# Hybrid state-space block: every second state's scan input turned into PSUM by TensorE, C broadcast by DMA

### What does this kernel compute?

```python
x = x + mamba(layernorm(x))
x = x + ffn(layernorm(x))          # attention over heads within a token, 8 gated experts
x = x + linear_attention(layernorm(x))
x = x + ffn(layernorm(x))

# mamba
xi, z = split(x @ in_proj.T)                       # 256 + 256 channels
xc = silu(causal_conv4(xi) + conv_b)
dt_lo, B, C = split(xc @ x_proj.T, [8, 24])        # 16 states
dt = softplus(dt_lo @ dt_proj.T + dt_b);  A = -exp(A_log)
h_t = exp(dt_t * A) * h_{t-1} + dt_t * B_t * xc_t  # per channel and state, over the tokens
y_t = sum over states of h_t * C_t
y = (y + Dp * xc) * silu(z);  return y @ out_proj.T
```

### What was edited?

Of the 32 states of a core 15 are "turned": their scan input isn't made by VectorE. ScalarE keeps u and B with the tokens on the partitions (`bt`, `ut`: made once per sequence, by TensorE products and transposes and ScalarE copies), multiplies them per token tile (`bu`, four 128x256 activations), and TensorE transposes the eight 128x128 blocks into banks 0 and 1 (`but`), from where the scan reads. States that aren't turned keep `b`, `bx` and banks 2 and 3, so the two kinds alternate between two places. The rows of C go to a DRAM tensor and come back broadcast over the partitions by DMA, one state at a time, into one of 4 buffers; TensorE's `c` and ScalarE's `cc` go. For half 1 of sequence 0 the convolution is one product with the unweighted projection, a ScalarE scaling with bias, and three VectorE multiply-adds; the other halves get their bias by one float32 product, and the taps are multiplied by VectorE (half 0) and GpSimd (half 1). The splitting of the bias rows into bf16 parts is done once and later. Buffers for the parts of B are shared. The four lists are put in a new order; among others, VectorE takes `qk` of tiles 0, 1 and 3 in a0 instead of 1, and 6 gated experts of a0 instead of 1, and gives up `pv` of tile 3.

```diff
+C_SLOTS = 4
+TURNED = {0: (3, 5, 7, 9, 11, 13, 15), 1: (1, 3, 5, 7, 9, 11, 13, 15)}
...
 VECTOR_PLAN = """
-m0.norm m0.taps m0.rows:0 m0.rows_low:0 m0.rows:1 m0.weights m1.norm m0.rows_low:1 m0.xc:0 m0.xc:1 m0.z:0 m0.bc m0.s:0
-m0.s:1 m0.dt:0 m0.dt:1 m1.xc:0 m0.bc_low m1.xc:1 m0.z:1 m0.u:0 m0.u:1 m1.z:0 m0.bx:0 m0.scan:0 m1.z:1 m0.bx:1
-m0.scan:1 m0.bx:2 m1.bc m0.scan:2 m1.s:0 m0.bx:3 m0.scan:3 m1.dt:0 m0.bx:4 m0.scan:4 m0.bx:5 m1.s:1 m0.scan:5 m0.bx:6
-m0.scan:6 m1.u:0 m0.bx:7 m0.scan:7 m0.bx:8 m1.dt:1 m0.scan:8 m0.bx:9 m0.scan:9 m0.bx:10 m0.scan:10 m0.bx:11 m0.scan:11
...
+m0.norm m0.taps m1.norm m0.taps1 m0.weights m0.xc:0 m0.xc:1 m0.bc m0.z:0 m0.z:1 m0.bc_low m0.s:0 m0.s:1 m0.dt:0
+m0.dt:1 m1.xc:0 m0.u:0 m0.u:1 m0.bx:0 m0.rows m0.scan:0 m1.xc:1 m0.bx:1 m1.z:0 m0.scan:1 m0.bx:2 m1.z:1 m0.scan:2
+m0.scan:3 m1.s:0 m1.bc m0.bx:4 m1.dt:0 m1.s:1 m0.scan:4 m0.scan:5 m0.bx:6 m1.dt:1 m0.scan:6 m0.scan:7 m1.u:0 m1.u:1
+m0.bx:8 m0.scan:8 m0.scan:9 m0.bx:10 m0.scan:10 m0.scan:11 m0.bx:12 m0.scan:12 m0.scan:13 m0.bx:14 m0.scan:14
+m1.bc_low m0.scan:15 m1.bx:0 m1.scan:0 m1.scan:1 m0.gate m1.bx:2 m1.scan:2 a0.norm m1.scan:3 m1.bx:4 m1.scan:4
...
-        c_sb = sb("c_sb", [P, 2, TOK])
+        c_sb = sb("c_sb", [P, C_SLOTS, TOK])
+        b_u = sb("b_u", [P, 2, TILES, HALVES * P])
+        c_rows = nc.dram_tensor("c_rows", (BATCH, STATE, TOK), FP32, kind="Internal").ap()
...
-        b_bank, c_bank, bx_bank = 0, 1, 2
+        b_bank, bx_bank, turned_bank = 0, 2, 0
...
+        def b_bank_of(g):
+
+            return bx_bank + 1 if is_turned(g - 1) else b_bank
+
+        def input_of(g):
+
+            first = turned_bank if is_turned(g) else bx_bank
+            return bank[:, first:first + HALVES, :]
...
+        def multiply_taps(eng, h):
+
+            tap = conv_in_w.rearrange("p (t h d) -> p t h d", t=CONV, h=HALVES)[:, :, h, :]
+            return eng.tensor_tensor(tap, tap, in_w[:, None, P * h:P * h + P].broadcast_to([P, CONV, P]), ALU.mult)
...
             sp.dma_start(conv_in_w[:, :], conv_w_d.partition_broadcast(P)).then_inc(s_conv_w.sem, 16)
-            sp.dma_start(rows[:, :], rows_d).then_inc(s_rows.sem, 16)
-            for t, s in ((pick, pick_d), (middle, middle_d), (dt_w[96:96 + RANK + 1, :], dt_w_d)):
+            sp.dma_start(dt_w[96:96 + RANK + 1, :], dt_w_d).then_inc(s_dt_w.sem, 16)
+            for t, s in ((pick, pick_d), (middle, middle_d)):
                 sp.dma_start(t[:, :], s).then_inc(s_middle.sem, 16)
             load_x(1)
+            sp.dma_start(rows[:, :], rows_d).then_inc(s_rows.sem, 16)
             for t, s in ((late[:, :], late_d), (up_w[:, :, :], up_d), (f_bdown[:, :], bdown_d),
                          (spread[:, :], spread_d.partition_broadcast(P))):
                 sp.dma_start(t, s).then_inc(s_late.sem, 16)
+
+            for b, s in enumerate(seqs):
+
+                sp.wait_ge(s_bcr.sem, s_bcr.at(b))
+                sp.dma_start(c_rows[b], s.bc_rest[STATE:2 * STATE, :]).then_inc(s_cr.sem, 16)
+                sp.wait_ge(s_cr.sem, s_cr.at(b))
+                for k in range(STATE):
+                    g = b * STATE + k
+                    if g >= C_SLOTS:
+                        sp.wait_ge(s_w.sem, g - C_SLOTS + 1)
+                    sp.dma_start(c_sb[:, g % C_SLOTS, :], c_rows[b, k].partition_broadcast(P)) \
+                        .then_inc(s_cl[g % C_SLOTS].sem, 16)
...
+                if step == "taps":
+
+                    pool.wait_ge(s_early.sem, 16)
+                    pool.wait_ge(s_conv_w.sem, 16)
+                    multiply_taps(pool, 1).then_inc(s_taps.sem, 1)
...
+                if step == "taps1":
+
+                    dve.wait_ge(s_tap.sem, 1)
+                    out = s.sp_e[:, 1, :]
+                    for t in reversed(range(CONV - 1)):
+                        late_by = CONV - 1 - t
+                        ins = dve.scalar_tensor_tensor(out[:, late_by:TOK], bank[:, s.low, 0:TOK - late_by],
+                                                       tap_w[:, 1, t:t + 1], out[:, late_by:TOK], ALU.mult, ALU.add)
+                        if t > 0:
+                            link(dve, s.steps, ins)
+                    ins.then_inc(s_tapped.sem, 1)
...
                 if step == "bx":
 
+                    g = b * STATE + k
                     if k == 0:
                         dve.wait_ge(s_u.sem, s_u.at(b))
-                    dve.wait_ge(s_bb.sem, s_bb.at(b, k + 1))
-                    if b * STATE + k >= 1:
+                    dve.wait_ge(s_bb.sem, plain_before(g) + 1)
+                    if g >= 1:
                         dve.wait_ge(s_scan.sem, s_scan.at(b, k))
-                    dve.tensor_tensor(d_bx, s.u[:, :, :],
-                                      bank[:, b_bank, None, :].broadcast_to([P, HALVES, TOK]), ALU.mult) \
+                    dve.tensor_tensor(input_of(g), s.u[:, :, :],
+                                      bank[:, b_bank_of(g), None, :].broadcast_to([P, HALVES, TOK]), ALU.mult) \
                         .then_inc(s_bx.sem, 1)
                 if step == "scan":
 
-                    dve.wait_ge(s_bx.sem, s_bx.at(b, k + 1))
+                    g = b * STATE + k
+                    if is_turned(g):
+                        dve.wait_ge(s_but.sem, turned_before(g) + 1)
+                    else:
+                        dve.wait_ge(s_bx.sem, plain_before(g) + 1)
                     dve.wait_ge(s_da.sem, s_da.at(b, k + 1))
-                    if b * STATE + k >= 2:
+                    if g >= 2:
                         dve.wait_ge(s_w.sem, s_w.at(b, k - 1))
                     dve.tensor_tensor_scan(hs[:, k % 2, :, :].rearrange("p h t -> p (h t)"),
                                            d_a[:, k % 2, :, :].rearrange("p h t -> p (h t)"),
-                                           d_bx.rearrange("p h t -> p (h t)"), 0.0, ALU.mult, ALU.add) \
+                                           input_of(g).rearrange("p h t -> p (h t)"), 0.0, ALU.mult, ALU.add) \
                         .then_inc(s_scan.sem, 1)
...
+                if step == "tap":
+
+                    act.wait_ge(s_xi.sem, 1)
+                    act.activation(s.sp_e[:, 1, :], bank[:, s.low, :], ACT.Identity, scale=tap_w[:, 1, CONV - 1:CONV],
+                                   bias=w["conv_b"][:, 1:2]).then_inc(s_tap.sem, 1)
...
-                if step == "cc":
-
-                    act.wait_ge(s_cb.sem, s_cb.at(b, k + 1))
-                    if b * STATE + k >= 2:
-                        act.wait_ge(s_w.sem, s_w.at(b, k - 1))
-                    act.activation(c_sb[:, k % 2, :], bank[:, c_bank, :], ACT.Copy).then_inc(s_cc.sem, 1)
+                if step == "bt":
+                    act.wait_ge(s_ut.sem, s_ut.at(b, 1))
+                    act.activation(s.b_tok, bank[:, s.turn_bank[0], 0:TILES * STATE], ACT.Copy).then_inc(s_utc.sem, 1)
+                if step == "ut":
+                    act.wait_ge(s_ut.sem, s_ut.at(b, h + 2))
+                    act.activation(s.u_tok[:, :, h, :], by_tile(s.turn_bank[h]), ACT.Copy).then_inc(s_utc.sem, 1)
+                if step == "bu":
+
+                    n = turned_before(b * STATE + k)
+                    act.wait_ge(s_utc.sem, s_utc.at(b))
+                    act.wait_ge(s_utc.sem, s_utc.at(b, 1))
+                    if n >= 2:
+                        act.wait_ge(s_but.sem, n - 1)
+                    for c in range(TILES):
+                        ins = act.activation(b_u[:, n % 2, c, :], s.u_tok[:, c, :, :].rearrange("p h d -> p (h d)"),
+                                             ACT.Copy, scale=s.b_tok[:, STATE * c + k:STATE * c + k + 1])
+                    ins.then_inc(s_bu.sem, 1)
...
+                if step == "bias":
+
+                    pe.wait_ge(s_dt_w.sem, 16)
+                    if b == 1 and k == 1:
+                        pe.wait_ge(s_mnT.sem, s_mnT.at(b))
+                    mm(bank[:, high if k == 0 else low, :], conv_row[:, P * k:P * k + P], s.dt_lo[96:97, :], True, False)
                 if step == "conv":
 
                     h = k
                     pe.wait_ge(s_mnT.sem, s_mnT.at(b))
                     pe.wait_ge(s_const.sem, 1)
+                    if h == 1:
+                        pe.wait_ge(s_taps.sem, 1)
                     out = bank[:, high if h == 0 else low, :]
                     for t in range(CONV):
-                        mm(out, conv_in_w[:, P * (HALVES * t + h):P * (HALVES * t + h + 1)], s.m_nT[:, t:t + TOK],
-                           t == 0, False)
-                    pe.wait_ge(s_row_parts.sem, 1)
-                    mm(out, row["conv_b"][:, P * h:P * (h + 1)], ones[:, :], False, True).then_inc(s_conv.sem, 1)
+                        ins = mm(out, conv_in_w[:, P * (HALVES * t + h):P * (HALVES * t + h + 1)],
+                                 s.m_nT[:, t:t + TOK], False, t == CONV - 1)
+                    ins.then_inc(s_conv.sem, 1)
+                if step == "xi":
+
+                    pe.wait_ge(s_mnT.sem, s_mnT.at(b))
```

(138 more changed lines are left out.)

147 lines of the change are left out of this document (74 added, 73 removed).

### Where does the old version spend its time?

The page is one execution under the profiler, slowest core; times in us unless marked ns, Lnnn a source line. Parts: engine busy times, 40 slices in busy tenths (PEclk is TensorE's granted clock), DMA queues, the critical chain, the costliest instruction groups (busy, mean ns, idle before and its releaser), DMA issues. The chain is left out here.

```text
span 364.8 us, 4081 instructions; the slowest of 8 cores (359.8 to 364.8 us)
## 1 busy us (share of the span) xinstructions
PE 307.2 (84%) x1376; PEld 197.7 (54%) x1376; DVE 286.0 (78%) x414; ACT 170.2 (47%) x377; POOL 216.1 (59%) x128
## 2 busy tenths in 40 slices
PE   3999879787798999969969898869768887979995
PEld 1434323222333545555745688759445765959893
DVE  4547899999999999998994369955764889999461
ACT  3677797625643686422110862255356105130443
POOL 2060163755575778499650579965531865986795
PEclk9987885886888888858996899998885698999999
DMA  7600000000000000000000000000000000000002
GB/s 175 206 1 0 0 1 2 0 0 0 0 0 2 1 1 1 0 0 2 0 0 2 0 2 0 2 1 1 2 0 0 0 3 0 2 0 2 1 0 60
DMA packets 3285, 4.26 MB, mean 12 GB/s; under 512 B 406, under 2 KB 2591, under 8 KB 3136
## 3 DMA queue, kind: packets, MB, share of 16 engines
q1 hardware_dynamic: 3264, 4.00, 4.0%
HBM read 3.47 MB, written 0.52 MB: 11 GB/s over the span
## 5 line engine op out<-in xcount | busy, mean ns | idle before, releaser
L558 POOL TENSOR_TENSOR weighed<-hs,c_sb 128x1024 f32<-128x1024 f32 x32 | 78.1, 2445 | 66.8 <-ACT c_sb L1013 27.6
L1117 PE MATMUL bank<-q_arena,early 128*128 128x128 f32 (+2 forms) x496 | 86.8, 333 | 4.1 <-POOL q_arena L488 2.0
L1117 PE MATMUL bank<-weighed,early 128*128 128x512 f32 x128 | 75.1, 728 | 3.4 <-POOL weighed L558 3.4
L1117 PEld LDWEIGHTS bank<-q_arena,early 128*128 128x128 f32 x496 | 69.5, 203 | 13.3 <-issue 2.6
L738 DVE TENSOR_TENSOR_SCAN hs<-d_a,bank 128x1024 f32<-128x1024 f32 x32 | 73.1, 2284 | 1.1 <-DVE bank L729 0.3
L1117 PE MATMUL bank<-late,q_arena 128*128 128x128 f32 (+1 forms) x388 | 53.6, 292 | 5.0 <-ACT q_arena L1092 1.9
L1117 PEld LDWEIGHTS bank<-late,q_arena 128*128 128x128 f32 x388 | 51.0, 208 | 9.4 <-issue 3.0
L1005 ACT ACTIVATE d_a<-q_arena,middle 128x511 f32<-128x511 f32 x64 | 41.9, 710 | 16.6 <-DVE hs L738 16.5
L1117 PEld LDWEIGHTS bank<-weighed,early 128*128 128x128 f32 x128 | 28.5, 230 | 36.1 <-issue 28.2
L729 DVE TENSOR_TENSOR bank<-q_arena,bank 128x1024 f32<-128x1024 f32 x32 | 39.3, 1227 | 4.2 <-PE bank L1117 2.1
L600 POOL TENSOR_TENSOR q_arena<-q_arena 128x512 f32<-128x512 f32 x26 | 33.0, 1270 | 13.5 <-DVE q_arena L902 6.2
(11 more groups left out here) (152 smaller groups left out, 385.5 us busy)
## 6 DMA issues: line engine op xcount, KB each, us to landing
late<-in_late SPq DMA_DIRECT2D x1, 1061.0 KB
q_xin<-in_x SPq DMA_DIRECT2D x2, 256.0 KB, 5.8
conv_in_w<-in_conv_w SPq DMA_DIRECT2D x1, 512.0 KB, 7.1
out<-q_xa SPq DMA_DIRECT2D x4, 128.0 KB, 2.1
rows<-in_rows SPq DMA_DIRECT2D x1, 432.0 KB, 8.6
early<-in_early SPq DMA_DIRECT2D x1, 320.0 KB, 4.8
middle<-in_middle SPq DMA_DIRECT2D x1, 273.0 KB
spread<-in_spread SPq DMA_DIRECT2D x1, 132.0 KB
```

The lines of the kernel that those rows point to most:

```text
L558: pool.tensor_tensor(weighed[:, k % 2, :, :], hs[:, k % 2, :, :], c_sb[:, k % 2, None, :].broadcast_to([P, HALVES, TOK]), ALU.mult) \
L1117: return pe.matmul(out, lhsT, rhs, start=start, stop=stop)
```

### What were the times without the change?

| | before |
|---|---|
| median of 3 runs | 366.78 us (366.46 to 368.11) |
| time of the profiled execution | 366.64 us |
| its span (slowest core, core 4) | 364.8 us |
| spans of the 8 cores | 359.8 to 364.8 us |
| mean granted TensorE clock, core 4, and median of each die | 0.849; 0.925 and 0.898 |
| busy share PE, DVE, ACT, POOL | 84%, 78%, 47%, 59% |
| first and last scan start | 42.0 and 186.9 us |

### What did the forecast say?

VectorE was taken to set the pace of the scans, with TensorE limiting a pair to 6.2 us after the change. Gains of 12 + 2 - 1 = 13 us bring 366.8 to 354 us, range 344 to 364.

### Faster or slower?

The edit saved 3.7% of the run time.

| | before | changed |
|---|---|---|
| median, run side by side | 366.62 us (365.87 to 368.11) | 353.44 us (352.02 to 354.71) |
| ratio | | 0.9629 (95% interval 0.9569 to 0.9688) |
| span of the slowest core, core 4 | 364.8 us | 352.3 us |
| busy DVE, PE, ACT, POOL | 286.0, 307.2, 170.2, 216.1 us | 278.0, 306.2, 165.6, 213.9 us |
| last of sequence 0's scans ends | 106.9 us | 100.5 us |

The kernel is faster by 13.2 us, 3.7%; forecast were 12.8 us. The medians are over all executions, the ratio over the fast ones alone. VectorE's busy time falls by only 8.0 us, and the last scan even ends later: the new order puts more of sequence 0's first ffn between the scans of sequence 1, so that less is left behind them.

A forecast was written before the change was run, and what follows sets the result against it.

The forecast's parts named there:

- VectorE sets the pace: State scans: scans of 2.28 us and products of 1.23 us follow almost without idle time, 7.0 us of VectorE per pair.
- TensorE holds a pair at 6.2 us: State pairs: TensorE's sums, one broadcast and eight transposes, 4.4 + 0.45 + 1.4 us, keep a pair from VectorE's 5.8 us.
- A gain of 0.8 us a pair, 12 us in all: State scans: a pair goes from 7.0 to about 6.2 us, on some 15 pairs, 12 us gained.
- ScalarE's four activations of 1.7 us fit beside the rest: Turned states: four activations of 0.42 us each replace two copies of C and fit into ScalarE's idle half.
- The broadcasts of C by DMA cost nothing: Loads of C during the scans: the broadcasts by DMA find empty queues; no time was charged for them.
- The first scan comes 2 us earlier: Before the scans: changed convolution and later splitting of rows bring the first scan forward about 2 us, an estimate without a row.
- Work moved to VectorE gives 1 us back: First attention: work moved to VectorE there loses perhaps 1 us of the gain.
- The way to a slower time, 372 us: Turned states: hand-offs through TensorE's in-order list idle VectorE 1.6 us more than saved per state; slower by over 0.5%: chance 0.11.

### Why was the prediction right, and which of its steps were not?

The forecast was 354 us against 366.8 before; measured were 353.4 against 366.6. The main cause was the forecast one: VectorE set the pace of the state scans and got rid of 15 of its 32 products. With everything else of the change in place and only those 15 products given back to VectorE, the kernel took 368.0 us, more than the 364.6 us of the kernel before beside it. With the 15 turned states but the old order and the old sharing of the attention work it took 353.3 us. The kernel before with nothing changed but C loaded by DMA took 366.4 us; 366.4 - 353.3 = 13.1 us is what turning brought, together with the new convolution, and the convolution showed no gain of its own. In the new order turning brought 368.0 - 353.3 = 14.7 us or more, measured with every transpose made twice. The rest of the change cost 368.0 - 364.6 = 3.4 us, 1.8 of them with C by DMA alone. The forecast had 12 us for turning and a gain of 2 - 1 = 1 us for the rest. Its sum came out because the first was too small and the second had the wrong sign, and that is luck.

*VectorE sets the pace: right.* A pair of states took 7.30 us on it before and takes 5.83 us now, the sum of two scans and one product (2 x 2.29 + 1.23 = 5.81 us), with no wait inside the pair on a core with a granted clock of 1.00.

*TensorE holds a pair at 6.2 us: right at the clock of the core from which it was read, wrong for the others.* The forecast added the rows of core 4, whose clock was about 0.76, got 4.4 + 0.45 + 1.4 us, and took that for the new limit. In the changed kernel core 4 was granted 0.81 where the pairs are undisturbed: the same work took 4.38 + 0.44 + 1.23 = 6.05 us, TensorE was busy 18.37 of 18.40 us, and the pairs took 6.00 to 6.25 us. On core 0, at a clock of 1.00, the same work is 3.76 + 0.39 + 1.04 = 5.2 us and fits under VectorE's 5.8. From the start of the first scan to that of the last the two cores with the lower clock needed 149 us and the other six 142 to 145.5, where before all eight had needed 145. On core 4 VectorE's largest waits there were for TensorE, 2.3 us for a step of the attention and 1.6 us, over all 32 scans, for the transposes. In the time it is a small thing: three executions of the changed kernel with every core granted 0.93 or more took 351.9 to 352.7 us, four with two or more cores at 0.86 or 0.87 took 354.2 to 356.5 us; that this is the pairs' doing wasn't tested. Making every transpose twice left the time at 353.3 us, on cores granted 0.94 there; what it would cost at 0.81 wasn't measured.

*A gain of 0.8 us a pair, 12 us in all: near in size, for another reason.* VectorE's pair became shorter by 1.5 us at the full clock and by 1.1 to 1.3 us on core 4. In the new order the turned states shortened the time from the first to the last scan start by 162.5 - 141.9 = 20.6 us on core 0 and by 162.5 - 148.8 = 13.7 us on core 4 (158.0 - 136.6 = 21.4 us of VectorE's work on core 0: 18.4 us are products, the rest mostly two operations that no longer ran beside GpSimd's). In the old order, on core 0, VectorE's busy time up to the last scan fell by 16.0 us, and 5 of them came back as idle time, so that 16 - 5 = 11 us were gained. Of its 12.0 us of idle time 7.0 were waits for decays from ScalarE, the longest of 4.4 us because ScalarE's list had a step ahead of them that waited for TensorE. Behind the start of the last scan both kernels need 175 us. The forecast's cut sat inside the pairs of every core. At the full clock there is none there, and what the order loses between them was by chance nearly as large.

*ScalarE's four activations of 1.7 us fit beside the rest: right.* They took 25.1 us for 15 states, 1.67 us each, and ScalarE is busy 165.6 of 352.3 us.

*The broadcasts of C by DMA cost nothing: nearly.* The queues were empty and GpSimd never waited for a load. Alone, however, it made the kernel 0.6% slower (366.4 against 364.6 us). GpSimd's products started earlier, without TensorE's broadcasts and ScalarE's copies of C ahead of them, and ran into VectorE operations with two inputs in SBUF, which took 2.35 and 2.13 us instead of 0.68. That this explains the 1.8 us was read from one core's trace, not tested; the 3.1 us that the two lost fit the 2.6 us by which the scans of sequence 0 ended later. What the DMA buys is room in PSUM: bank 1, which had held the broadcast of C, became half of the second place for scan inputs.

*The first scan comes 2 us earlier: right, and worth nothing that can be seen.* It starts at 40.4 us instead of 42.0 on core 4, at 39.9 instead of 41.7 on the median core. With half 1 of sequence 0 convolved by folded taps again it started 2.0 us later on the median core and the last scan of sequence 0 ended 1.3 us later, yet the time was no longer. Part of the 2 us may not be the convolution's: the kernel before with C by DMA alone, which has the old one, also began its scans at 40.0 us on the median core.

*Work moved to VectorE gives 1 us back: mis-sized.* VectorE's busy time fell by 8.0 us instead of 18.5, so 10.5 us came back. Some 6.7 us of these are no work: three 128x2048 products with both inputs in SBUF took 17.1 us beside GpSimd's operations, where such three took 10.4 us before and take 6.9 us undisturbed. Without turning, the new order, sharing and convolution together cost 368.0 - 366.4 = 1.6 us over C by DMA alone. With turning no cost shows. Sequence 0's first ffn is done 29 us earlier (211.6 instead of 240.4 us), but sequence 1's only 4.7 us (256.6 instead of 261.3), and the old order with the turned states is as fast. As far as these runs resolve it, the order is a different way to spend the freed time, not a source of it.

*The way to a slower time, 372 us: not met, and wrongly summed.* The forecast priced hand-offs that leave VectorE idle for 1.6 us more than they save, which on 15 states would be 24 us and 391 us; 372 us fits an idle time of 1.6 us in place of the 1.23 us saved. On core 4 the scans waited 1.6 us for the transposes in all.

### What carries over to other kernels?

When one engine sets the pace, moving a sixth of its recurring work (18.5 of 112 us of scans and products here) to engines with spare time pays, even where their busy share looks close to full: add up the receiving engine's work at each clock that the cores of the kernel before were granted, since the slowest core counts, and check the limit by doubling the moved work. Expect less than the freed time where the order stays: 5 of 16 us came back here as waits, the longest of them behind another engine's list, which had a step for a later stage ahead of what the faster engine now needed. An engine that gets its inputs earlier also runs earlier, and what it then runs beside has to be looked at before the relief is called free.
